# A float32 linear layer with per-sequence adapters: low-rank products as pairs of 64-row tiles, placed ahead of the last k-tile

**Profile.** One profiled execution on the slowest core, in us unless ns is written; L12 is line 12 of the kernel. 1 busy time (PEld: TensorE's weight loads), 2 busy tenths in 40 slices (PEclk: granted clock), 3 DMA queues, 4 the chain that ended last, 5 costly groups with the idle time before them and its releaser, 6 DMA issues.

```text
span 179.6 us, 2290 instructions
## 1 busy us (share of the span) xinstructions
PE 174.7 (97%) x852; PEld 137.8 (77%) x852; DVE 117.4 (65%) x151; ACT 73.2 (41%) x99; POOL 24.8 (14%) x28
## 2 busy tenths in 40 slices
PE   7999999999999999999999999999999999999992
PEld 5786786667886887888888778768788888888881
DVE  4777999999999999922381257099990275620023
ACT  3318529406529499252422021750520735326000
POOL 1074348284020000000003200000000000000000
PEclk9999999999999999999999999999999999999999
DMA  6899992462003060998068200015000000604106
GB/s 173 292 395 386 390 387 87 172 209 91 0 0 117 0 231 8 277 331 317 9 232 248 108 0 0 4 47 187 2 0 0 4 0 0 235 0 175 62 0 234
DMA packets 12779, 24.28 MB, mean 135 GB/s; under 512 B 1760, under 2 KB 1760, under 8 KB 12768
## 3 DMA queue, kind: packets, MB, share of 16 engines
q1 hardware_dynamic: 11808, 20.98, 33.4%
q0 software_dynamic: 960, 3.15, 5.0%
HBM read 15.74 MB, written 8.39 MB: 134 GB/s over the span
## 4 chain that ended last, share of the span: by engine, by line
PE 66%; DVE 19%; issue 5%; DMA 3%; ACT 3%; POOL 2%; SPq 1%; DVEq 0%; ACTq 0%
PE g L723 12%; PE g L719 12%; PE g L727 12%; PE h L719 8%; PE h L727 8%; PE h L723 8%; DVE x_lo L506 4%; DVE hq L583 3%; DMA w_raw<-w 3%; DVE w_lo L495 2%; PE h L732 2%; DVE w_raw L513 1%; DVE x_sb L547 1%; DVE fa L598 1%; DVE w_raw L518 1%
## 5 line engine op out<-in xcount | busy, mean ns | idle before, releaser
L332 ACT ACTIVATE x_hi<-x_sb 128x1024 fp32r<-128x1024 f32 (+1 forms) x32 | 30.3, 950 | 49.1 <-PE h L719 12.1
L506 DVE TENSOR_TENSOR x_lo<-x_sb,x_hi 128x1024 fp32r<-128x1024 f32 (+1 forms) x20 | 20.8, 1044 | 17.6 <-ACT x_hi L332 17.3
L719 PE MATMUL g<-x_hi,w_hi 128*128 128x512 f32 x96 | 31.5, 396 | 0.1
L727 PE MATMUL g<-x_hi,w_lo 128*128 128x512 f32 x96 | 30.6, 390 | 0.0
L506 DVE TENSOR_TENSOR x_over<-x_sb,x_hi 128x1024 fp32r<-128x1024 f32 x12 | 14.7, 1223 | 12.9 <-ACT x_hi L332 12.9
L719 PEld LDWEIGHTS g<-x_hi,w_hi 128*128 128x128 f32 x96 | 17.8, 188 | 5.6 <-issue 1.0
L723 PE MATMUL h<-x_lo,w_hi 128*128 128x512 f32 x64 | 20.8, 391 | 0.3 <-DVE x_lo L506 0.3
L719 PE MATMUL h<-x_hi,w_hi 128*128 128x512 f32 x64 | 21.0, 394 | 0.0
L727 PEld LDWEIGHTS g<-x_hi,w_lo 128*128 128x128 f32 x96 | 18.0, 188 | 3.8
L723 PE MATMUL g<-x_lo,w_hi 128*128 128x512 f32 x64 | 20.9, 392 | 0.0
L727 PE MATMUL h<-x_hi,w_lo 128*128 128x512 f32 x64 | 20.7, 390 | 0.0
(11 more groups left out here) (67 smaller groups left out, 239.3 us busy)
## 6 DMA issues: line engine op xcount, KB each, us to landing
x_sb<-x SPq DMA_DIRECT2D x32, 256.0 KB, 5.2
out<-fa SPq DMA_DIRECT2D x24, 256.0 KB, 2.2
w_raw<-w SPq DMA_DIRECT2D x16, 256.0 KB, 6.9
out<-fb SPq DMA_DIRECT2D x8, 256.0 KB, 2.0
a_raw<-lora_a,a_at POOLq DMA_INDIRECT x8, 3.5
b_raw<-lora_b,b_at POOLq DMA_INDIRECT x4, 6.2
idx_sb<-idx SPq DMA_DIRECT2D x1, 4.0 KB, 4.8
bias_sb<-bias SPq DMA_DIRECT2D x1, 4.0 KB, 10.6
```

The source lines that it names most:

```text
L332: nc.scalar.activation(x_high(s, p, k), x_source(p, k), ACT.Copy).then_inc(x_hi_done[p], 1)
L506: nc.vector.tensor_tensor(x_low(s, p, k), x_source(p, k), x_high(s, p, k).bitcast(F32), ALU.subtract).then_inc(x_lo_done[p], 1)
L719: return nc.tensor.matmul(bank[j][:], w_high(p, k)[:, j * P:(j + 1) * P], x_high(s, p, k), start=start, stop=False, skip_group_check=p in ...
L727: return nc.tensor.matmul(bank[j][:], w_low(p, k)[:, j * P:(j + 1) * P], x_high(s, p, k), start=False, stop=(k == HALF - 1), skip_group_ch ...
```

**Starting point.**

- time, median of 3 runs (lowest to highest): 180.79 us (180.6 to 181.11)
- the profiled execution's own time: 181.42 us
- its span in the profile: 179.6 us
- TensorE busy (852 matmuls): 174.7 us, 97%
- VectorE busy: 117.4 us, 65%
- ScalarE busy: 73.2 us, 41%
- granted TensorE clock, mean: 0.999 of full
- low-rank matmuls (L732), 128x512, mean of one: 24 onto `h`: 392 ns; 8 onto `g`: 393 ns
- last stores, 256 KB from `fb`, issue to landing: 2.0 us

**Task.**

```
# x (8, 256, 1024), W (1024, 1024), b (1024), A (32, 1024, 16), B (32, 16, 1024), idx (8), all f32
base_out = einsum('bti,oi->bto', x, W) + b
lora_h   = einsum('bti,bir->btr', x, A[idx])
lora_out = einsum('btr,bro->bto', lora_h, B[idx])
out      = x + base_out + lora_out * 2.0
```

**Change tried.** The four 128-row, 512-column matmuls of a low-rank block become eight of 64 rows and 256 columns, one for each sequence and bank. They are issued in pairs: the upper 64 rows onto one bank, the lower 64 rows onto another; the third and fourth pair wait until the first and second have ended (`rows_done`), since they write the other half of the same banks. `hs` needs no zeros, so four memsets go. In A22T4 and S4B22 the block now stands ahead of the last k-tile, and the last k-tile signals `done`; the block between S2T2 and S3T3 moves behind S3T3. In the first super-step VectorE makes the low part of T1's second half ahead of C11's eviction, and `hs_low` and `split_b` of the second chunk come behind the parts of S3 and T3; ScalarE's `hs_high` and `b_sign` move likewise, and the first bank of `h` is evicted (`fh`) earlier. The last eviction and store are cut into two halves of 256 tokens.

```diff
@@ -38,6 +38,7 @@
 ONTO = (S2T2, S3T3, A22T4, S4B22)
 B11, B12, B21, B22 = range(4)
 PAIRS = (slice(0, 2), slice(2, 4))
+ALL, FIRST, SECOND = slice(0, N), slice(0, N // 2), slice(N // 2, N)
 def lora_linear_kernel(nc, x, idx, w, bias, lora_a, lora_b, out):
...
@@ -198,6 +199,9 @@
         HP_BANK = (g[3], h[0])
+        ADAPTED = (1, 3, 3, 4)
         block = ctx.enter_context(nc.Block())
         @block.sync
...
@@ -258,7 +262,7 @@
                 for j in range(HALF):
                     sp.wait_ge(g_read, 16 * s + 12 + j + 1)
                     store(2 * s, HALF + j, fa[:, j, :], fa_stored[j])
-                for j in range(HALF):
+                for j in range(HALF if s + 1 < SUPERS else HALF - 1):
                     sp.wait_ge(h_read, 12 * s + 8 + j + 1)
                     store(2 * s + 1, j, fb[:, j, :], fb_stored[j])
                 if s + 1 < SUPERS:
...
@@ -266,9 +270,14 @@
                         sp.wait_ge(ring_read, x_tile(s, S4B22, k) + 1)
                         load_x(s + 1, B22, k)
+            for tokens in (FIRST, SECOND):
+                sp.wait_ge(h_read, 12 * SUPERS + (1 if tokens == SECOND else 0))
+                first = (HALF - 1) * N + tokens.start
+                sp.dma_start(out[CHUNKS - 1, :, first:first + N // 2], fb[:, HALF - 1, tokens]
+                             ).then_inc(fb_stored[HALF - 1], 16)
             for j in range(HALF):
                 sp.wait_ge(fa_stored[j], SUPERS * 3 * 16)
-                sp.wait_ge(fb_stored[j], SUPERS * 16)
+                sp.wait_ge(fb_stored[j], SUPERS * 16 + (16 if j == HALF - 1 else 0))
         @block.gpsimd
         def _(pool):
...
@@ -356,8 +365,6 @@
                 for row in range(ROWS):
                     rows, tokens = own(row)
                     act.wait_ge(hq_added, (2 * s + c) * 6 + 5 + row)
-                    if row == 0:
-                        act.wait_ge(hs_cleared, 4)
                     nc.scalar.activation(hs[rows, c, tokens], hq[rows, :], ACT.Copy).then_inc(hs_hi_done, 1)
             def biased(s, j, out_tile, done, tile):
...
@@ -365,12 +372,11 @@
                 nc.scalar.activation(out_tile[:, j, :], g[j][:], ACT.Identity, bias=bias_sb[:, tile:tile + 1]
                                      ).then_inc(g_read, 1)
-            def fh(s):
-                for j in range(HALF):
-                    act.wait_ge(h_done, 12 * s + j + 1)
-                    if s >= 1:
-                        act.wait_ge(fa_stored[j], s * 3 * 16)
-                    nc.scalar.activation(fa[:, j, :], h[j][:], ACT.Copy).then_inc(h_read, 1)
+            def fh(s, j):
+                act.wait_ge(h_done, 12 * s + ADAPTED[j])
+                if s >= 1:
+                    act.wait_ge(fa_stored[j], s * 3 * 16)
+                nc.scalar.activation(fa[:, j, :], h[j][:], ACT.Copy).then_inc(h_read, 1)
             def f2(s):
                 for j in range(HALF):
...
@@ -401,11 +407,13 @@
             hs_high(0, 0)
             act.wait_ge(s1_done, 1)
             high_w(S1T1, PAIRS[0])
+            fh(0, 0)
             act.wait_ge(t1_done, 1)
             high_x(0, S1T1, PAIRS[0])
             act.wait_ge(s1_done, 2)
             high_w(S1T1, PAIRS[1])
-            fh(0)
+            for j in range(1, HALF):
+                fh(0, j)
             act.wait_ge(t1_done, 2)
             high_x(0, S1T1, PAIRS[1])
             h_first(0, 1)
...
@@ -413,12 +421,11 @@
             high_x(0, S2T2, PAIRS[0])
             act.wait_ge(s2_done, 1)
             high_w(S2T2, PAIRS[0])
-            hs_high(0, 1)
             act.wait_ge(t2_done, 2)
             high_x(0, S2T2, PAIRS[1])
             act.wait_ge(s2_done, 2)
             high_w(S2T2, PAIRS[1])
-            b_sign(0, 1)
+            hs_high(0, 1)
             act.wait_ge(t3_done, 1)
             high_x(0, S3T3, PAIRS[0])
             act.wait_ge(s3_done, 1)
...
@@ -429,6 +436,7 @@
             high_x(0, S3T3, PAIRS[1])
             act.wait_ge(s3_done, 2)
             high_w(S3T3, PAIRS[1])
+            b_sign(0, 1)
             for i in range(2):
                 act.wait_ge(t4_done, i + 1)
                 high_x(0, A22T4, PAIRS[i])
...
@@ -600,15 +609,15 @@
             def c22(s):
                 for j in range(HALF):
-                    dve.wait_ge(h_done, 12 * s + 4 + j + 1)
+                    dve.wait_ge(h_done, 12 * s + 4 + ADAPTED[j])
                     dve.wait_ge(g_read, 16 * s + 8 + j + 1)
                     nc.vector.tensor_tensor(fa[:, j, :], h[j][:], fa[:, j, :], ALU.add).then_inc(h_read, 1)
-            def c12(s):
-                for j in range(HALF):
-                    dve.wait_ge(h_done, 12 * s + 8 + j + 1)
-                    dve.wait_ge(g_read, 16 * s + 4 + j + 1)
-                    nc.vector.tensor_tensor(fb[:, j, :], h[j][:], fb[:, j, :], ALU.add).then_inc(h_read, 1)
+            def c12(s, j, tokens=ALL):
+                dve.wait_ge(h_done, 12 * s + 8 + j + 1)
+                dve.wait_ge(g_read, 16 * s + 4 + j + 1)
+                nc.vector.tensor_tensor(fb[:, j, tokens], h[j][:, tokens], fb[:, j, tokens], ALU.add
+                                        ).then_inc(h_read, 1)
             dve.wait_ge(off_diag_made, 1)
             nc.vector.tensor_single_scalar(ident[:], off_diag[:], 0, op=ALU.is_equal).then_inc(ident_made, 1)
...
@@ -616,10 +625,6 @@
             nc.vector.tensor_scalar(low_bit[:], lane[:], 4, 1, ALU.logical_shift_right, ALU.bitwise_and
                                     ).then_inc(low_bit_made, 1)
             nc.vector.tensor_single_scalar(lane_r[:], lane[:], R - 1, op=ALU.bitwise_and).then_inc(lane_r_made, 1)
-            for c in range(2):
-                for row in range(ROWS):
-                    nc.vector.memset(hs[row * P // 2:(row + 1) * P // 2, c, (1 - row) * T:(2 - row) * T].bitcast(F32),
-                                     0.0).then_inc(hs_cleared, 1)
             dve.wait_ge(low_bit_made, 1)
             nc.vector.tensor_scalar(is_low[:], low_bit[:], 1.0, 0.0, ALU.mult, ALU.add).then_inc(sign_made, 1)
             nc.vector.tensor_scalar(sign[:], low_bit[:], -2.0, 1.0, ALU.mult, ALU.add).then_inc(sign_made, 1)
...
@@ -651,23 +656,22 @@
             low_w(S1T1, PAIRS[0])
             make_t1(0, 1)
             low_w(S1T1, PAIRS[1])
+            low_x(0, S1T1, PAIRS[1])
             dve.wait_ge(bias_loaded, 16)
             c11(0)
-            low_x(0, S1T1, PAIRS[1])
             add_h(0, 1)
             for i in range(2):
                 make_t2(0, i)
                 make_s2(i)
-                if i == 1:
-                    hs_low(0, 1)
                 low_x(0, S2T2, PAIRS[i])
                 low_w(S2T2, PAIRS[i])
-            split_b(0, 1)
             for i in range(2):
                 make_t3(0, i)
                 make_s3(i)
                 low_x(0, S3T3, PAIRS[i])
                 low_w(S3T3, PAIRS[i])
+            hs_low(0, 1)
+            split_b(0, 1)
             make_t4(0, 0)
             make_t4(0, 1)
             for i in range(2):
...
@@ -711,7 +716,10 @@
                 c22(s)
                 for k in PAIRS:
                     low_x(s, S4B22, k)
-            c12(SUPERS - 1)
+            for j in range(HALF - 1):
+                c12(SUPERS - 1, j)
+            for tokens in (FIRST, SECOND):
+                c12(SUPERS - 1, HALF - 1, tokens)
         @block.tensor
         def _(pe):
...
@@ -727,16 +735,32 @@
                 return nc.tensor.matmul(bank[j][:], w_low(p, k)[:, j * P:(j + 1) * P], x_high(s, p, k),
                                         start=False, stop=(k == HALF - 1), skip_group_check=p in ONTO)
-            def low_rank(c, half, j, bank, done):
+            def low_rank_row(c, half, j, bank, row):
                 tile = half * HALF + j
-                nc.tensor.matmul(bank[j][:], b_rows[:, c, tile * P:(tile + 1) * P], hs[:, c, :],
-                                 start=False, stop=True, skip_group_check=True).then_inc(done, 1)
+                rows, tokens = slice(row * P // 2, (row + 1) * P // 2), slice(row * T, (row + 1) * T)
+                return nc.tensor.matmul(bank[j][:, tokens], b_rows[rows, c, tile * P:(tile + 1) * P],
+                                        hs[rows, c, tokens], start=False, stop=True, skip_group_check=True)
+            def low_ranks(n, c, half, bank, done=None):
+                for j in (2, 3):
+                    low_rank_row(c, half, j, bank, 0).then_inc(rows_done, 1)
+                    low_rank_row(c, half, j - 2, bank, 1).then_inc(rows_done, 1)
+                for j in (0, 1):
+                    pe.wait_ge(rows_done, 4 * n + 2 * j + 2)
+                    for row in range(ROWS):
+                        last = low_rank_row(c, half, j + 2 * row, bank, row)
+                        if done is not None:
+                            last.then_inc(done, 1)
             def low_rank_ready(s, c):
                 pe.wait_ge(hs_lo_done, ROWS * (2 * s + c + 1))
                 pe.wait_ge(b_split, 2 * s + c + 1)
```

(27 more changed lines are left out.)

**After the run.** Change in run time: +1.4%.

The kernel became slower: 183.05 us, median of 5 runs (182.98 to 183.38), against 180.63 us for the kernel before beside it; the ratio is 1.0136, 95% interval 1.0116 to 1.0155. Measured once more it came out at 1.0122 (1.0091 to 1.0153).

The account below looks back on a forecast made before the run. The prediction took TensorE to bound the kernel at the steady stages; blocks 0.8, removed waits 1.1 and tail 0.1 summed to 2.0 us saved, from 180.8 to 178.8 us, range 177.0 to 180.6.

Parts of the forecast that it names:

- the low-rank block itself: Eight low-rank blocks on TensorE: 0.81 us each against 0.92, 0.11 saved; seven count, 0.8 us.
- two 64-row matmuls do run side by side: Within a low-rank block: if the two products of a pair overlap, a pair streams in about 0.115 us.
- four pairs stream in 0.45 us: Within a low-rank block: the four pairs of 256-column products were to stream in 0.46 us.
- the price of the change of tile shape: At a low-rank block's ends: changing tile shape, with the entry, was estimated to cost 0.15 us a block.
- The stand before the third pair: Within a low-rank block: the third pair waits for the first to end, standing for some 0.2 us.
- the other side: Low-rank blocks: pair halves don't overlap and each waits for weights, 1.4 us a block, 183.0 us in all; slower had 0.12.
- The 1.1 us that two removed waits were to bring: First super-step: of two 0.7 us weight-load waits, for T1's split and before S3T3, about 1.1 us reaches the span.
- My term for the tail: Kernel's end: two half additions of 0.4 us each replace one of 0.69, last store half as long; 0.1 us gained.

**Why the prediction was wrong.**

I had forecast 178.8 us, 2.0 us faster; measured were 183.05 against 180.63, slower by 1.36%.

**The main cause is the low-rank block itself, which I had sized at 0.81 us and which takes 1.10.** Four full products took 0.92, so each block loses 0.18 us where I had it save 0.11. With the old block put back in the changed kernel the time was 181.23 us, 1.0014 of before (0.9994 to 1.0034); with the paired block alone put into the old kernel it was 182.15, 1.0067 of before (1.0046 to 1.0089). What I had right: two 64-row matmuls do run side by side, and four pairs stream in 0.45 us. What failed is the price of the change of tile shape. I estimated 0.15 us for going there and back, from the one row that shows 0.11 us behind another shape change. In the trace it is 0.09 + 0.11 us on the way in and 0.10 + 0.11 on the way out, 0.41 in all: at both ends TensorE stands for some 0.1 us, and then the first weight load of the new shape lies bare. Two blocks issued as one, in which no pair had to wait, bear this out: they took 1.34 us, 0.94 for eight pairs and 0.40 for one way in and out. The stand before the third pair is 0.25 us, I had said 0.2. So 0.45 + 0.41 + 0.25 = 1.11. Rows from which most of this could be read were there before, at the adapter's first products, of 32 columns. They began 0.09 us late: the full matmul ahead of them started at 102.48, so 102.71 was due, and they started at 102.80, together with the load of their first weights:

```profile
102.48 0.39 PE L727 MATMUL h<-x_hi,w_lo 128*128 128x512 f32 x1
102.80 0.16 PEld L783 LDWEIGHTS g<-x_sb,a_raw 128*32 128x32 f32 x8 [0.35 <-issue]
```

The row behind them had a bare load of 0.11 us. I took that one part and put 0.04 us for the other three.

The Trainium skill says in "TensorEngine Tiling (Array Packing)", Key Properties, that changing the tiling mode drains TensorE and that different tiles load weights and multiply in parallel; the trace agrees with both, with 0.09 to 0.10 us of standing at each change and with pairs of one start. The Trainium skill, "TensorE: Matmul & The Clock Gate", section LDWEIGHTS (loading the stationary operand), puts the time of a weight load at its columns and not its rows; here too the load for 64 rows and that for 128 both lay bare for 0.11 us.

**A paired pair is not slow.** The time that I gave for the other side, 183.0 us, was nearly the measured one, but for a reason that does not hold: I had the halves of a pair run one after the other, each with a wait for its weights. That it came near is luck. With two blocks issued as one, pairs followed each other every 0.12 us and the joint block took 1.34 us instead of 2 x 1.10. (That kernel was slower as a whole, 184.24 us; by its trace the later eviction held up the next loads.)

**The 1.1 us that two removed waits were to bring did not come.** These were waits of 0.7 us each in the first super-step, for the split of T1 and for the eviction ahead of S3T3. With the new order alone, with the old block, the kernel took 181.31 us, 1.0020 of before (1.0005 to 1.0036). The waits are gone from where they were, but in the first super-step a chain on VectorE and ScalarE sets the pace, and TensorE only meets it elsewhere. In the profiles T4's making starts at 61.44 us before (in an execution 0.8 us above its median) and at 61.53 after; the eviction that releases A22T4 comes behind it at 66.50 and 66.59. TensorE started A22T4 at 67.4 instead of 68.0, but its first weight loads waited 0.7 us in all for that eviction, and the matmuls behind the first three started at 68.80 instead of 68.72. VectorE's work was only put in another order, and the order was no help to its last item. A wait that goes is worth something only if the chain that caused it gets shorter.

**What adds up.** Behind the start of A22T4 in the first super-step there are six blocks, 6 x 0.18 = 1.1 us. In the second super-step the first bank of a paired block ends with its third pair, so the eviction of `h` began 114.34 - 113.45 = 0.89 us after the block's start instead of 113.39 - 112.96 = 0.43. It and T2's low part (129.94 instead of 129.00) both came some 0.95 us later than before, TensorE reached S2T2 only 0.59 later, and S2T2 lost 0.36 us; with the old block put back this wait was as before. The split tail lost some 0.2 in the profile, as a store of half the size took as long (2.1 against 2.0 us) and was issued later. Together 1.7 us, what the two profiles differ by (1.6). My term for the tail was a gain of 0.1 us; in the times no effect of the tail shows (181.23 us with it and 181.31 without, both with the old block and the new order).

**The rest, 0.6 to 0.8 us, lies by the profiles in the new order; why stays open.** The profiled executions of before took 0.3 to 0.8 us more than their medians, with waits of 0.5 and 2.0 us for the adapter's gather, so the comparison above hides what the new order costs ahead of A22T4 of the first super-step. With the paired block alone in the old order the profiled execution was at its kernel's median (182.13 and 182.15 us). There T4's making started at 60.75 us, the eviction that releases A22T4 at 65.81, and the matmuls behind A22T4's first three at 68.03, against 61.53, 66.59 and 68.80 after the whole change. So 0.77 of the 0.9 us between the spans of these two kernels (180.3 and 181.2) stand ahead of that point: the new order did not only fail to shorten the chain, it made it longer (with the old block, too, T4's making started at 61.30 and 61.60 us in the new order).

A candidate for the reason is read from the traces. An eviction moved ahead of T1's high part on ScalarE waits for the first block, and VectorE stood 0.99 us behind it. But it stood there 0.96 and 0.60 us with the old block too, in kernels of 181.31 and 181.23 us, so this alone does not explain the difference. With that eviction put back the idle time went and the ratio was 1.0101 (1.0076 to 1.0127) instead of 1.0136 and 1.0122, which points there but is within the intervals.

**What to carry to other kernels.**

Price a change of tile shape at both ends, with the stand and the bare weight load at each, before counting what the smaller tiles save; a block has to be long enough to carry about 0.4 us, and several blocks of one shape belong together. Where a tile must wait for another's end, put other tiles of the same shape between them. In a stage that another engine's chain sets, ask when the chain's last item comes, not whether a wait disappears.

**What was not expected of the hardware.**

In the block of 64-row tiles the two weight loads of a pair ran at once, and those of the next pair started 0.11 us after them (161.84 and 161.95 us), although each lasts 0.18 us in the records. With two blocks issued as one, loads and streams of 256 columns so kept an even pace of 0.12 us a pair. And the third pair, which waits for the end of the first on the same engine, started its weight loads about 0.08 us after that modelled end (161.85 + 0.39 = 162.24; the loads 162.32), and ahead of the second pair's (162.07 + 0.28 = 162.35).
